# The slot table of the routed experts: one-hot products on chip in place of 64 scatters and a reload

## The diff under test

The scatters, the table in memory, its zeroing, its reload and the transpose are taken out. For each of the 64 pairs (choice k, token tile t) a position is split into the slot tile (`outer`) and the row in it (`inner`). GpSimd makes two f16 patterns for each pair: `where` (128 tokens x 128 rows, 1 at the token's row) and `which` (128 tokens x 72 slot tiles, the token's number less 2048 at its slot tile). TensorE adds the 64 products `where`^T `which` up in one PSUM tile, three for each step from step 10 on; the patterns lie in a ring of four, in the memory of `excl` and `tmp`. VectorE adds 2048 at the end, which gives `IDS`. There are four more VectorE operations behind `POS`, two more at the stage's start (one copy is moved from a later step), and one more iota on GpSimd.

```diff
--- before.py
+++ after.py
@@ -1526,27 +1526,26 @@
     sid_i, sid = s.sb("sid_i", [P, SLOT_TILES], I32), s.sb("sid", [P, SLOT_TILES])
     ecmp, ef = s.sb("ecmp", [P, SLOT_TILES, NE]), s.sb("ef", [P, SLOT_TILES])
     tok_i, tok = s.sb("tok_i", [P, TILES], I32), s.sb("tok", [P, TILES])
-    table = s.sb("table", [SLOT_TILES, P])
+    lane_i, lane = s.sb("lane_i", [P, P], I32), s.sb("lane", [P, P])
+    RING, PAIRS, MIDDLE = 4, TOPK * TILES, 2048.0
+    inner, outer, rest = more[:, 0:2, :], more[:, 2:4, :], more[:, 4:6, :]
+    where = [t[:].rearrange("p t e -> p (t e)").bitcast(F16)[:, q * P:(q + 1) * P] for t in (excl,) for q in range(RING)]
+    which = [tmp[:].rearrange("p t e -> p (t e)").bitcast(F16)[:, q * P:q * P + SLOT_TILES] for q in range(RING)]
     pG, pU = [s.ps(f"pG{i}", [P, BT]) for i in range(2)], [s.ps(f"pU{i}", [P, BT]) for i in range(2)]
     pY = [s.ps(f"pY{i}", [P, D]) for i in range(2)]
     pC = s.ps("pC", [P, 512])
     pI = s.ps("pI", [P, SLOT_TILES])
     gb_in, iotas, route_steps, exp_in, exp_out = s.sem("gb_in"), s.sem("iotas"), s.sem("route_steps"), s.sem("exp_in"), s.sem("exp_out")
     counts_in, counted, placed = s.sem("counts_in"), s.sem("counted"), s.sem("placed")
-    zero_ready, zeroed, scattered, table_in, ids_full = (s.sem(n) for n in ("zero_ready", "zeroed", "scattered", "table_in", "ids_full"))
+    hot_ready, hot_used = s.sem("hot_ready"), s.sem("hot_used")
     gate_full, up_full, silu_ready, h_ready = (s.counter(n, 1) for n in ("gate_full", "up_full", "silu_ready", "h_ready"))
     hh_ready, hl_ready, y_full, y_out = (s.counter(n, 1) for n in ("hh_ready", "hl_ready", "y_full", "y_out"))
-    COUNT_AT = 3
+    COUNT_AT, IDS_AT = 3, 10
 
     with nc.Block() as block:
         @block.sync
         def _(sp):
             sp.dma_start(gb[:], gb_d.partition_broadcast(P)).then_inc(gb_in, 16)
-            sp.wait_ge(zero_ready, 1)
-            by_slot = slots_d.rearrange("(s p) a -> s (p a)", p=P)
-            sp.dma_start(by_slot, table[:]).then_inc(zeroed, 16)
-            sp.wait_ge(scattered, 16 * TOPK * TILES)
-            sp.dma_start(table[:], by_slot).then_inc(table_in, 16)
 
         @block.gpsimd
         def _(pool):
@@ -1554,20 +1553,19 @@
             nc.gpsimd.iota(tok_i[:], pattern=[[P, TILES]], base=0, channel_multiplier=1).then_inc(iotas, 1)
             nc.gpsimd.iota(steps_i[:], pattern=[[0, NE], [P, TILES]], base=0, channel_multiplier=0).then_inc(iotas, 1)
             nc.gpsimd.iota(sid_i[:], pattern=[[1, SLOT_TILES]], base=0, channel_multiplier=0).then_inc(iotas, 1)
+            nc.gpsimd.iota(lane_i[:], pattern=[[1, P]], base=0, channel_multiplier=0).then_inc(iotas, 1)
             nc.gpsimd.memset(earlier[:], 0.0).then_inc(iotas, 1)
             nc.gpsimd.memset(ones[:], 1.0).then_inc(iotas, 1)
-            pool.wait_ge(iotas, 6)
+            pool.wait_ge(iotas, 7)
             nc.gpsimd.affine_select(out=earlier[:], in_=earlier[:], compare_op=ALU.is_ge, fill=1.0, base=0,
                                     pattern=[[-1, P]], channel_multiplier=1).then_inc(iotas, 1)
-            pool.wait_ge(iotas, 7)
-            nc.gpsimd.memset(table[:], 0.0).then_inc(zero_ready, 1)
-            pool.wait_ge(zeroed, 16)
             pool.wait_ge(placed, 1)
-            nc.gpsimd.nop(nofuse=True)
-            for t in range(TILES):
-                for k in range(TOPK):
-                    nc.gpsimd.indirect_dma_start(out=slots_d, out_offset=bass.IndirectOffsetOnAxis(ap=POS[:, k, t:t + 1], axis=0),
-                                                 in_=tok[:, t:t + 1], in_offset=None).then_inc(scattered, 16)
+            for n in range(PAIRS):
+                k, t = n // TILES, n % TILES
+                if n >= RING:
+                    pool.wait_ge(hot_used, n - RING + 1)
+                nc.gpsimd.tensor_scalar(where[n % RING], lane[:], inner[:, k, t:t + 1], None, ALU.is_equal)
+                nc.gpsimd.tensor_scalar(which[n % RING], sid[:], outer[:, k, t:t + 1], tok[:, t:t + 1], ALU.is_equal, ALU.mult).then_inc(hot_ready, 1)
 
         @block.tensor
         def _(pe):
@@ -1589,8 +1587,15 @@
                 three_products(nc, pY[t % 2][:], lambda k: hh[:, k, js], lambda k: hl[:, k, js],
                                lambda k: W2[0][:, NE, k, :], lambda k: W2[1][:, NE, k, :], FK).then_inc(y_full.sem, 1)
 
+            def identities(g):
+                for n in range(3 * (g - IDS_AT), min(3 * (g - IDS_AT) + 3, PAIRS)):
+                    pe.wait_ge(hot_ready, n + 1)
+                    nc.tensor.matmul(pI[:], where[n % RING], which[n % RING], start=(n == 0), stop=(n == PAIRS - 1)).then_inc(hot_used, 1)
+
             for g in range(STEPS):
                 up(g)
+                if g >= IDS_AT:
+                    identities(g)
                 if g == COUNT_AT:
                     pe.wait_ge(counts_in, 1)
                     nc.tensor.matmul(pC[:, 0:256], earlier[:], picked[:].rearrange("p t e -> p (t e)"), start=True, stop=True)
@@ -1601,8 +1606,6 @@
                         down(t)
             for t in range(TILES - 4, TILES):
                 down(t)
-            pe.wait_ge(table_in, 16)
-            nc.tensor.transpose(pI[:], table[:], ident[0:SLOT_TILES, 0:SLOT_TILES]).then_inc(ids_full, 1)
 
         @block.scalar
         def _(act):
@@ -1642,12 +1645,14 @@
                 return t[:].rearrange("p t e -> p (t e)")
 
             def softmax_in():
-                dve.wait_ge(iotas, 7)
+                dve.wait_ge(iotas, 8)
                 dve.wait_ge(gb_in, 16)
                 link(V.reduce_max(mx[:], L[:], AX.X))
                 V.tensor_tensor(tmp[:], L[:], over_e(mx[:]), ALU.subtract).then_inc(exp_in, 1)
                 link(V.tensor_copy(eidx[:], eidx_i[:]))
-                link(V.tensor_copy(tok[:], tok_i[:]))
+                link(V.tensor_scalar(tok[:], tok_i[:], MIDDLE, None, ALU.subtract))
+                link(V.tensor_copy(sid[:], sid_i[:]))
+                link(V.tensor_copy(lane[:], lane_i[:]))
 
             def softmax_out():
                 dve.wait_ge(exp_out, 1)
@@ -1704,11 +1709,15 @@
                 for k in range(TOPK):
                     link(V.tensor_tensor(tmp[:], oh[k][:], excl[:], ALU.mult))
                     link(V.reduce_sum(posf[:, k, :], tmp[:], AX.X))
-                V.tensor_copy(POS[:], posf[:]).then_inc(placed, 1)
+                link(V.tensor_copy(POS[:], posf[:]))
+                link(V.tensor_scalar(rest, posf[:], 1.0 / P, (P - 1) / (2.0 * P), ALU.mult, ALU.subtract))
+                link(V.tensor_scalar(rest, rest, ROUND, None, ALU.add))
+                link(V.tensor_scalar(outer, rest, ROUND, None, ALU.subtract))
+                V.scalar_tensor_tensor(inner.rearrange("p k t -> p (k t)"), outer.rearrange("p k t -> p (k t)"), -float(P),
+                                       posf[:].rearrange("p k t -> p (k t)"), ALU.mult, ALU.add).then_inc(placed, 1)
 
             def expert_table():
                 link(V.tensor_scalar(GW[:], w[:], gates[:, 2:3], None, ALU.mult))
-                link(V.tensor_copy(sid[:], sid_i[:]))
                 link(V.tensor_tensor(ecmp[:], sid[:].unsqueeze(2).broadcast_to([P, SLOT_TILES, NE]),
                                      ends[0][:].unsqueeze(1).broadcast_to([P, SLOT_TILES, NE]), ALU.is_ge))
                 link(V.reduce_sum(ef[:], ecmp[:], AX.X))
@@ -1765,8 +1774,8 @@
             for t in range(TILES - 4, TILES):
                 result(t)
             y_out.wait(dve, TILES, 0)
-            dve.wait_ge(ids_full, 1)
-            V.tensor_copy(IDS[:], pI[:])
+            dve.wait_ge(hot_used, PAIRS)
+            V.tensor_scalar(IDS[:], pI[:], MIDDLE, None, ALU.add)
 
 
 def steps_of(eng, n, step):
```

## What the kernel has to compute

```python
    def _L0_ffn_ref(x, gate_w, gate_bias, w1, w2, w3, sw1, sw2, sw3):
        import jax, jax.numpy as jnp
        import numpy as np
        DIM = 256
        INTER = 512
        E = 8
        TOPK = 2
        ROUTE_SCALE = 1.0

        def _mlp(x, w1, w2, w3):
            h = jax.nn.silu(x @ w1.T) * (x @ w3.T)
            return h @ w2.T
        shape = x.shape
        xt = x.reshape(-1, DIM)
        T = xt.shape[0]
        logits = xt @ gate_w.T
        scores = jax.nn.softmax(logits.astype(jnp.float32), axis=-1)
        original_scores = scores
        biased = scores + gate_bias
        _, indices = jax.lax.top_k(biased, TOPK)
        weights = jnp.take_along_axis(original_scores, indices, axis=1)
        weights = (weights * ROUTE_SCALE).astype(x.dtype)
        combine = (jax.nn.one_hot(indices, E, dtype=weights.dtype) * weights[..., None]).sum(axis=1)
        y = jnp.zeros_like(xt)
        for e in range(E):
            y = y + _mlp(xt, w1[e], w2[e], w3[e]) * combine[:, e:e + 1]
        z = _mlp(xt, sw1, sw2, sw3)
        return (y + z).reshape(shape)

    x = x + jnp.tanh(g_xattn[0]) * _L0_xattn_ref(...)
    x = x + jnp.tanh(g_ffn[0]) * _L0_ffn_ref(_layernorm(x, axis=-1), ...)
    x = x + jnp.tanh(g_xattn[1]) * _L1_xattn_ref(...)
    x = x + jnp.tanh(g_ffn[1]) * _L1_ffn_ref(_layernorm(x, axis=-1), ...)
    return x
```

## The kernel as it stood

| | before |
|---|---|
| median of three executions | 2278.15 us (2271.85 to 2279.02) |
| the profiled execution, own time | 2261.47 us |
| its span | 2259.8 us |
| mean granted TensorE clock | 0.908 |

### One profiled run, no edit

The page is one execution under the profiler, slowest core; times in us unless marked ns, Lnnn a source line. Parts: engine busy times, 40 slices in busy tenths (PEclk is TensorE's granted clock), DMA queues, the critical chain, the costliest instruction groups (busy, mean ns, idle before and its releaser), DMA issues. The chain is left out here.

```text
span 2259.8 us, 45795 instructions
## 1 busy us (share of the span) xinstructions
PE 1749.2 (77%) x14311; PEld 1163.0 (51%) x14312; DVE 1442.3 (64%) x2962; ACT 1076.2 (48%) x2519; POOL 1019.9 (45%) x1471
## 2 busy tenths in 40 slices
PE   0588888882382689999995899999999989992375
PEld 0344444441240355666663676777666667771123
DVE  4356666666961244444444777777777777876797
ACT  1266666663520122222221666666666666671464
POOL 1655665522717102232324666665665566640005
PEclk9699999995586799999997999999999999995598
DMA  3000000003700001222213222333232222311002
GB/s 103 10 11 11 10 10 10 10 1 104 223 2 0 1 24 54 67 71 68 71 51 91 69 67 70 80 80 77 72 78 75 67 69 69 76 34 39 0 0 75
DMA packets 91476, 118.43 MB, mean 52 GB/s; under 512 B 18465, under 2 KB 60857, under 8 KB 91321
## 3 DMA queue, kind: packets, MB, share of 16 engines
q1 hardware_dynamic: 76216, 90.16, 14.9%
q0 software_dynamic: 8576, 17.87, 2.9%
q10 hardware_dynamic: 6528, 8.39, 1.1%
HBM read 56.40 MB, written 17.90 MB: 33 GB/s over the span
## 5 line engine op out<-in xcount | busy, mean ns | idle before, releaser
L1060 POOL TENSOR_SCALAR a_P<-a_P,a_RS 128x256 f32<-128x256 f32 x512 | 255.6, 499 | 239.1 <-DVE a_RS L1342 209.7
L1229 ACT ACTIVATE a_P<-a_pS,a_NM 128x256 f32<-128x256 f32 x512 | 237.8, 471 | 203.7 <-DVE a_NM L1338 203.2
L814 DVE TENSOR_REDUCE a_M<-a_pS 128x2 f32<-128x512 f32 x256 | 164.7, 685 | 147.1 <-PE a_pS L625 146.7
L1338 DVE TENSOR_REDUCE a_NM<-a_pS 128x2 f32<-128x512 f32 x256 | 174.7, 682 | 30.9 <-PE a_pS L1146 28.0
L1238 ACT ACTIVATE a_PH<-a_pT 128x512 f16<-128x512 f32 x256 | 154.1, 602 | 74.6 <-PE a_pT L1154 63.9
L1348 DVE TENSOR_TENSOR a_PL<-a_pT,a_PH 128x512 f16<-128x512 f32 x256 | 172.4, 673 | 13.5 <-ACT a_PH L1238 13.4
L1154 PE MATMUL a_pT<-g_ident,a_P 128*128 128x128 f32 x1024 | 156.0, 275 | 23.9 <-POOL a_P L1060 21.5
L753 ACT ACTIVATE a_PT<-a_pT 128x512 f32<-128x512 f32 x256 | 139.0, 597 | 71.6 <-PE a_pT L644 71.4
L1154 PEld LDWEIGHTS a_pT<-g_ident,a_P 128*128 128x128 f32 x1024 | 119.9, 141 | 42.5 <-POOL a_P L1060 19.4
L1921 ACT ACTIVATE me_hh<-me_pH 128x512 f16<-128x512 f32 x72 | 43.0, 597 | 175.7 <-PE me_pH L1908 156.2
L1145 PE MATMUL a_pS<-a_KD,a_QS 128*128 128x256 f16 x512 | 126.4, 274 | 0.0
(11 more groups left out here) (421 smaller groups left out, 5218.3 us busy)
## 6 DMA issues: line engine op xcount, KB each, us to landing
a_KD<-a_KN SPq DMA_DIRECT2D x128, 128.0 KB
a_QS<-a_QN SPq DMA_DIRECT2D x128, 128.0 KB
mr_stage<-mw SPq DMA_DIRECT2D x24, 512.0 KB, 4.7
ys<-me_yb SPq DMA_DIRECT2D x72, 128.0 KB
a_ctxin<-ctxT SPq DMA_DIRECT2D x32, 256.0 KB, 2.8
a_KZ<-a_KN SPq DMA_DIRECT2D x64, 128.0 KB
g_X<-x SPq DMA_DIRECT2D x1, 4096.0 KB, 14.8
rows<-mr_row ACTq DMA_DIRECT2D x32, 128.0 KB, 3.7
```

Of the source, the lines that this page charges most:

```text
L814: nc.vector.reduce_max(M[:, :, a, p2], pS[a][:], AX.X).then_inc(s_max.sem, 1)
L1060: last = nc.gpsimd.tensor_scalar(P32[u % 4][:, a, :], P32[u % 4][:, a, :], RS[u % 4][:, a:a + 1], LIFT, ALU.mult, ALU.mult)
L1229: last = nc.scalar.activation(P32[u % 4][:, a, :], pS[u % 2][:, a, :], ACT.Exp, bias=NM[u % 4][:, a:a + 1], accum_out=SM[u % 4][:, a:a + 1])
L1338: nc.vector.tensor_reduce(NM[u % 4][:], pS[u % 2][:], AX.X, ALU.max, negate=True).then_inc(s_max.sem, 1)
```

## Forecast, written ahead of the run

TensorE was taken to set the shared expert's stage, with the routed experts waiting for it. The sum was 2278 - 71 (scatter stall removed) + 8 (added work) = 2215 us, range 2198 to 2243 us.

## Measured

New time over old: 0.9704, so faster.

| | before | after |
|---|---|---|
| median | 2275.0 us (2269.62 to 2279.02, 4 executions) | 2207.64 us (2203.64 to 2210.85, 4 executions) |
| ratio | | 0.9704 (95% interval 0.9675 to 0.9734) |
| span of the profiled execution | 2259.8 us | 2205.0 us |
| shared expert, from the load of the gate bias to the write of `IDS` | 621.6 to 840.1: 218.5 us | 624.0 to 785.7: 161.7 us |

The account below looks back on a forecast made before the run.

Parts of the forecast that it names:

- The gain of 71 us: Shared expert, 665 to 757 us: without scatters, 121 matmuls take 20.9 us instead of 92, all on the critical path.
- What the stall is: Shared expert: the 64 scatters hold back what the other engines need to go on; mechanism not named, 71 us.
- The rival: code that must be loaded here anyway: Shared expert: the stall belongs to code loading and stays, added 8 us give 2286 us; 0.03 for slower.
- The added work, 8 us in the forecast: Shared expert: 64 matmuls with weight loads, 6.9 us, and six small VectorE operations, 1.2 us; GpSimd's patterns fit beside them.
- the bound for GpSimd: Shared expert: a pattern pair takes at most 1.0 us, all 64 take 64 us, inside roughly 100 us left.
- The products themselves: Shared expert, TensorE: 64 added matmuls, each priced at its weight load's 108 ns, 6.9 us.
- The forecast's net gain of 63 us: Whole kernel: 71 us removed and 8 us added, from 2278 to 2215 us.

Follow-up runs that it names:

- run 48: Not a follow-up run: the words belong to "TensorE had run 48 steps of gate and up products", the loop before the last stage.

## Review

### Why the prediction was right in its direction, and where a term missed

The main cause of the outcome: 64 indirect scatters, issued by GpSimd one behind the other every 1.27 us, held back TensorE's signals to ScalarE and VectorE, and so made the shared expert 73.0 us longer. With the scatters left out and the rest of the old kernel kept, that stage took 145.5 us instead of 218.5 us. The change has no scatters, so all of that went; it gave 16.2 us back for its own work (161.7 us), and the stage became 56.8 us shorter. The forecast was 2215 us within 2198 to 2243 us; the kernel measured 2207.6 us after 2275.0 us, a ratio of 0.9704 (0.9675 to 0.9734).

**The gain of 71 us.** The forecast took the scatters' stretch of 92 us and put its 121 matmuls at the rate that the stage reached without scatters, 85 us for 493: 20.9 us instead of 92. Measured by leaving the scatters out: 73.0 us. This step held. It worked because it priced the stretch by the same engine's rate a few microseconds later, and not by the scatters' own time, which no engine seemed to wait for.

**What the stall is.** The forecast said only that the scatters hold back what the other engines need to go on. What comes late are TensorE's signals. In the old kernel a gate product that was over at 679.00 us was taken up by ScalarE at 710.83 us, and an up product that was over at 682.16 us by VectorE at 727.63 us, while signals between VectorE and ScalarE, and from these to TensorE, passed in under 0.1 us. VectorE's 67.4 us of waits that the profile put down to "remote" all ended, by the semaphore records of the trace, with such a signal. By an estimate from the late signals' distances (16.8 us for products of six matmuls, 11.2 us for two products of two matmuls each), TensorE's work counted as done at one matmul per 2.8 us. Forty scatters put into another stage, where the engines run loops and no code was loaded, made its 48 steps 40.8 us longer in the same manner.

**The rival: code that must be loaded here anyway.** It would have left the stall and given 2286 us. The trace even speaks for a connection at first sight: from 680 to 757 us the old kernel loaded no block of code, the changed one five. The Trainium skill ("Runtime: NRT & Kernel Launch", section "Instruction fetch mechanics") says that each engine's instructions are brought in by transfers of 16 KiB blocks while it runs; the trace agrees in size with its larger blocks (4 packets of the queue q8 in 0.07 MB). But the stall came just the same in the loops, where none was loaded, and it was gone without scatters, where the code of the three compute engines is the same. So no missing code is needed for the stall; that the old kernel loaded none there because TensorE stood fits this, but is argued.

**Which trait of the scatters.** Neither small writes nor GpSimd's way of issuing alone: 64 plain transfers of the same 128 x 4 bytes left the stage at 145.6 us when SyncE issued them and at 144.1 us when GpSimd did. The Trainium skill ("DMA: Bandwidth & Descriptors", section "SWDGE vs HWDGE vs iDMA") says that GpSimd makes the descriptors in software for direct and indirect transfers alike; the trace agrees that both went through the queue "software_dynamic", 2,048 packets for 64 of either, and yet only the indirect ones stalled anything. Nor is it the scatter as such: 32 of them, one every 2.80 us, cost nothing (144.3 us; at the 1.10 us that each of 40 in a row cost it would be 35 us more), while 40 in a row, one every 1.27 us, cost 43.9 us.

**The added work, 8 us in the forecast.** This term was mis-sized: it measured 16.2 us. The step that failed is the bound for GpSimd: a pair of patterns was to take at most 1.0 us, from 499 ns for a float tile twice as wide, and so to leave only a few small waits. The pair takes 1.30 us (618 ns for 128 columns, 679 ns for 72), and behind a short step of 2.6 us TensorE needs three pairs, 3.9 us of GpSimd. The ring of four then runs empty:

```profile
702.27 0.10 PEld L1593 LDWEIGHTS ms_pI<-ms_tmp,ms_excl 128*128 128x128 f16 x1 [1.02 <-POOL ms_tmp L1568]
702.28 0.21 PE L1593 MATMUL ms_pI<-ms_tmp,ms_excl 128*128 128x72 f16 x1 [0.90 <-POOL ms_tmp L1568]
```

These two rows are from the timeline of the changed kernel: the weight load and its matmul stand for about a microsecond until GpSimd's pattern is there. TensorE lost 8.8 us in ten such waits. The products themselves were priced well: where the patterns are ready, three take the 0.27 us from 698.29 to 698.56, so 64 take 5.8 us, against 6.9 us. The four VectorE steps behind the positions add about 1 us, by their own time. Together 15.6 us of the 16.2, worked out and not tried apart.

**The whole time.** By the stage the kernel should be 56.8 us faster, and the two profiled executions differ by 54.8 us (2259.8 and 2205.0 us). The medians differ by 67.4 us. The forecast's net gain of 63 us lies between the two, partly by luck: in the stage it was 6 us too high, because the added work was sized at half, and the medians differ by more than the stage gives. The rest of the medians' difference is not explained by a trace: the profiled execution of the old kernel (2261.5 us) was faster than each of its timed ones. Seven further executions of the old kernel had a median of 2268.45 us, which would make the difference 60.8 us. A likely place for the rest is the last stage, whose clock falls one way or the other: 58.4 us at a granted clock of 0.79 in the old kernel's profiled execution and 57.8 us at 0.80 in the changed kernel's, but 68.3 us at 0.55 in the old one without scatters. That other executions of the old kernel had the longer form is argued, not shown.

**Open.** Over which path TensorE's signals and the scatters meet was not shown, nor whether the products or only their signals were late, nor why seven to nine scatters pass before the first signal that is more than 1 us late. The plain transfers also wrote to neighbouring addresses and not to scattered ones; that was not tried apart from the form.

### What to carry to other kernels

Work off the critical path can still stop it: where every engine stands while one does something that nobody waits for, compare the rate of the critical engine in that stretch with its rate next to it, and price the gain by that. Before an indirect transfer is replaced by computation, space its issues or mix them with GpSimd's other work: 32 scatters 2.80 us apart cost nothing, 40 in a row cost 43.9 us (all 64 at that pace were not tried; they would take 64 x 2.80 = 179 us, more than the whole stage of 145.5 us, so here a closer spacing would have to be found). Work that is moved to an engine beside the critical path is sized by that engine's own rows for the same output type and shape, with the needed rate per step beside it, not by a wider tile of another type.

### What was unexpected in the hardware

- While scatters were issued every 1.27 us, TensorE's products were taken up later and later, in the old kernel 31.8 us after their end by ScalarE and 45.5 us by VectorE, and, by an estimate from the distances of these signals, one matmul counted as done per 2.8 us; signals of ScalarE and VectorE were not late, and 64 plain transfers of GpSimd at 540 ns each did no such thing.
- GpSimd's comparison with a column took about the same for 72 and for 128 columns, medians of 607 and 604 ns, when the output was f16.
- The last stage, with the same 195 recorded matmuls, took 57.8 us at a granted clock of 0.80 and 68.3 us at 0.55, the latter near TensorE's lower level of 1.2 GHz (0.50 of 2.4 GHz). Before it, in both cases, TensorE had run 48 steps of gate and up products at 0.97. The short form also came in the old kernel (58.4 us at 0.79), the long one also in the changed kernel with forty scatters in the stage before (67.7 us at 0.55).
